# A graph layer in one kernel: edge sums in five single-group places a block, and the second normed form of the first sweep on ScalarE

### Which function is being tuned?

```python
xn = layernorm(x)                                            # no weights
x = x + segment_sum(edge_weight[:, None] * xn[dst], src)     # sums over edges
      + mix(xn)
x = x + ffn(layernorm(x))

def mix(fx):     # attention without a score matrix, 8 heads of 32, then an MLP of 1024
    x_mid = layernorm(fx, ln1_w, ln1_b) @ Wx.T + bx
    q, k, v = softmax(x_mid @ Wq.T, -1), softmax(x_mid @ Wk.T, -2), x_mid @ Wv.T   # k: over all nodes
    h = (q @ (k.T @ v)) @ Wo.T + bo + fx
    return gelu(layernorm(h, ln2_w, ln2_b) @ W1.T + b1) @ W2.T + b2 + h

def ffn(x):      # 8 experts, all used, weighted by a softmax of a router
    w = softmax(x @ Wr + br)
    h = relu(bn(x @ W1[e] + b1[e])); h = relu(bn(h @ W2[e] + b2[e]))
    return sum over e of w[:, e] * (h @ Wo[e] + bo[e])
```

### What was edited?

The third sweep now has 49 blocks instead of 52: a lead chunk of two blocks, eleven of four, and a last one of three. Each block has at least five groups; four of its five places hold one group without a loop, the fifth is a loop over what is left. There are 24 places in a chunk, six for each block, of which five are used. Two PSUM banks and two sets of selecting matrices are used in turn, and VectorE makes the four matrices of a group with two instructions over 4 x 128 columns. The gather's indices go through DRAM. In the first sweep one set of statistics serves both normed forms, and ScalarE makes the second straight from x. The biases of the second sweep are split into three bfloat16 parts, added by one product over three rows. Five sorting steps move between the first and the second sweep.

```diff
-HALF_AT = ((0, 0), (1, 0), (1, 1), (2, 1), (3, 0), (4, 0), (4, 1), (5, 1))
+SLOTS = 5
+PER_STEP = 6
-SORT_B_END = -(-(len(NET) - sum(SORT_A)) // SORT_B)
+SORT_AB = 5
+SORT_B_END = -(-(len(NET) - sum(SORT_A) - SORT_AB) // SORT_B)
-BLOCKS = CHUNKS * CT
+BLOCKS = TILES
+LEAD = 2
+TAIL_C = TILES - LEAD - (CHUNKS - 2) * CT
...
+        def groups_of(eng, starts, j, s_, group):
+            if s_ < SLOTS - 1:
+                group(starts[j] + s_, 0)
+            else:
+                with eng.Fori(starts[j] + s_, starts[j + 1]) as q:
+                    group(q, 1)
+        def places(nt_next):
+            blocks = CT if nt_next == CT else nt_next - 1
+            return [(e_, w_, j, s_) for e_ in range(EXP) for w_ in range(3) for j in range(blocks) for s_ in range(SLOTS)
+                    if j * PER_STEP + s_ == e_ * 3 + w_]
...
@@ ScalarE, first sweep
+            def norm(i):
+                act.wait_ge(ax_stats, i + 1)
+                nc.scalar.activation(sds[:, 0, :], mv[:, :, 1], ACT.Sqrt, bias=eps_ln[:, 0:1])
+                nc.scalar.activation(sds[:, 1, :], mv[:, :, 1], ACT.Sqrt, scale=1.0 + LN_EPS,
+                                     bias=eps_twice[:, 0:1]).then_inc(ax_sd, 1)
+            def norm_twice(i, b):
+                act.wait_ge(hn_scaled, i + 1)
+                if i:
+                    act.wait_ge(hn_T, i)
+                for j in range(CT):
+                    ins = nc.scalar.activation(hn[:, j, :], xa[b][:, j, :], ACT.Identity, scale=rstds[:, 1, j:j + 1],
+                                               bias=hn_shift[:, j:j + 1])
+                ins.then_inc(hn_ready, 1)
...
@@ TensorE, second sweep
-                    ins = mm(tile(0, j), ones[0:1, :], bo_row[0:1, :], start=False, stop=True)
+                    ins = mm(tile(0, j), bias_ones[:, :], bias_rows[:, 0, :], start=False, stop=True)
...
@@ TensorE, third sweep
-                with pe.Fori(a, z) as q:
+                def group(q, again):
+                    pe.wait_ge(rows_ready, q + 1)
+                    pe.wait_ge(select_ready, q + 1)
                     for t in range(GT):
-                        if t == 0:
-                            pe.wait_ge(rows_ready, (q + 1) * GT)
-                        pe.wait_ge(select_ready, q * GT + t + 1)
-                        mm(ps[:, 6, 0:D], select[:, t, :], ring[...]).then_inc(tiles_used, 1)
+                        ins = mm(sums, select[:, buf[1], t, :], ring[...])
+                    ins.then_inc(groups_used, 1)
+                groups_of(pe, starts, j, s_, group)
...
@@ VectorE, first sweep
             def norm(i, b, it, sort=0):
...
-                normalize(xa_n[b], xa[b], CT, mv, sd, rstd).then_inc(axn, 1)
-                v.wait_ge(axn, i + 1)
-                row_stats(xa_n[b], CT, stats, mv, ax_stats)
-                sort_steps(sort)
-                v.wait_ge(ax_sd, 2 * i + 2)
-            def norm_end(i, b):
-                normalize(hn, xa_n[b], CT, mv, sd, rstd).then_inc(hn_ready, 1)
+                link(V.reciprocal(rstds[:, :, :], sds[:, :, :]))
+                V.scalar_tensor_tensor(out=hn_shift[:, :], in0=mv[:, :, 0], scalar=-1.0, in1=rstds[:, 1, :],
+                                       op0=ALU.mult, op1=ALU.mult).then_inc(hn_scaled, 1)
+                for j in range(CT):
+                    ins = V.tensor_scalar(xa_n[b][:, j, :], xa[b][:, j, :], mv[:, j, 0:1], rstds[:, 0, j:j + 1], ALU.subtract, ALU.mult)
+                ins.then_inc(axn, 1)
...
@@ VectorE, third sweep
-                with v.Fori(a, z) as q:
-                    for t in range(GT):
-                        if t % 2 == 0:
-                            v.wait_ge(tiles_used, q * GT + t + 2)
-                        V.tensor_scalar(select[:, t, :], iota[:, :], row_of[:, bass.ds(q * GT + t, 1)],
-                                        recs[:, bass.ds(q, 1), 1, t], ALU.is_equal, ALU.mult).then_inc(select_ready, 1)
+                def group(q, again):
+                    v.wait_ge(groups_used, q + (1 + again))
+                    V.tensor_tensor(hots, iota[:, :].unsqueeze(1).to_broadcast([P, GT, P]),
+                                    row_of[:, bass.ds(q * GT, GT)].unsqueeze(2).to_broadcast([P, GT, P]),
+                                    ALU.is_equal).then_inc(hots_made, 1)
+                    v.wait_ge(hots_made, q + 1)
+                    V.tensor_tensor(hots, hots, w, ALU.mult).then_inc(select_ready, 1)
```

More of the change, by code:

```diff
@@ L43 @@
 LAST_EC = E - (P - 1) * EC
-BLOCKS = CHUNKS * CT
+BLOCKS = TILES
+LEAD = 2
+TAIL_C = TILES - LEAD - (CHUNKS - 2) * CT
+C_LOOPED = (CHUNKS - 3) // 2
+assert LEAD * P >= MIN_W and 0 < TAIL_C <= CT and CHUNKS - 3 == 2 * C_LOOPED
 UNIT = 4
@@ L184, in build @@
             gT = mb("gT", [P, HM, CW])
+            bias_in, bias_of = mb("bias_in", [BIAS_PARTS, 2, D]), mb("bias_of", [BIAS_PARTS, 2, D])
+            bias_part = [mb(f"bias_part{q}", [BIAS_PARTS, 2, D], BF16) for q in range(BIAS_PARTS)]
+            bias_rows = mb("bias_rows", [BIAS_PARTS, 2, D], BF16)
+            bias_ones = mb("bias_ones", [BIAS_PARTS, P], BF16)
             ekT = gT[:, 0:2, :]
@@ L296, in ahead, with c_ahead, block_no, c_rows @@
             last(FULL, 0, FULL // 2)
[L298 to L302, removed]
+        def c_ahead(eng, first, step, last):
+            first()
+            step(0, 0, LEAD, CT)
+            with eng.Fori(0, C_LOOPED) as it:
+                for q in (0, 1):
+                    step(it * 2 + (1 + q), 1 - q, CT, CT)
+            step(CHUNKS - 2, (CHUNKS - 2) % 2, CT, TAIL_C)
+            last(CHUNKS - 1, (CHUNKS - 1) % 2, TAIL_C)
+        def block_no(i, k):
+            return k if isinstance(i, int) and i == 0 else i * CT + (LEAD - CT + k)
+        def c_rows(a, i, nt):
+            return a[bass.ds(block_no(i, 0) * P, nt * P), :].rearrange("(t p) d -> p t d", p=P)
+        idx_parts = ((x1[0], 0, HEAD_T), (x1[1], HEAD_T, MID_T), (cx, MID_T, TT))
+        assert max(z - a for _, a, z in idx_parts) <= CT * D
+        def block_starts(eng, n0, n):
+            return [eng.value_load(group_i[0:1, bass.ds(n0 + q, 1)], min_val=0, max_val=MAX_GROUPS) for q in range(n)]
+        def groups_of(eng, starts, j, s_, group):
[8 more added lines that the diff above has]
+                    if j * PER_STEP + s_ == e_ * 3 + w_]
         block = ctx.enter_context(nc.Block())
@@ L363, in gather_round @@
             def gather_round(r, first):
[L364 to L375, removed]
+                for g in range(IN_RING):
+                    pool.wait_ge(idx_staged[g], (r + 1) * 16)
+                    if not first:
+                        pool.wait_ge(groups_used, r * IN_RING + (g + 1 - IN_RING + 2))
+                    pool.sem_inc(pool_go, 1)
+                    for t in range(GT):
+                        pool.indirect_dma_start(
+                            ring[:, g * GT + t, :], None, xn_rows,
+                            bass.IndirectOffsetOnAxis(ap=gather_idx[:, g, t:t + 1], axis=0)).then_inc(gathered[g], 16)
             gather_round(0, True)
@@ L421, in _ @@
                 sp.dma_start(recs[:, a // UNIT:z // UNIT, :, :].rearrange("p t a u -> p (t a u)"), tab[:, a * 2:z * 2]).then_inc(s_, 16)
-            sp.wait_ge(idx_ready, 1)
+            for n_, (tmp, a, z) in enumerate(idx_parts):
+                sp.wait_ge(idx_ready, n_ + 1)
+                sp.dma_start(idx_rows[:, a:z], tmp[:, :, :].rearrange("p t d -> p (t d)")[:, 0:z - a].bitcast(U32)).then_inc(idx_stored, 16)
+                if n_ == 0:
+                    sp.wait_ge(idx_stored, 16)
+                    for g in range(IN_RING):
+                        sp.dma_start(gather_idx[:, g, :], idx_rows[:, g * GT:(g + 1) * GT]).then_inc(idx_staged[g], 16)
             rounds = sp.value_load(rounds_i[0:1, 0:1], min_val=2, max_val=MAX_ROUNDS)
-            for half in (0, 1):
-                sp.dma_start(gather_idx[:, half, :], idx[:, half * HALF:(half + 1) * HALF]).then_inc(idx_staged[half], 16)
-            sp.wait_ge(idx_ready, 2)
+            sp.wait_ge(idx_stored, 16 * len(idx_parts))
             with sp.Fori(0, rounds) as r:
[L429 to L437, removed]
+                for g in range(IN_RING):
+                    sp.wait_ge(gathered[g], (r + 1) * (16 * GT))
+                    sp.sem_inc(rows_ready, 1)
+                    sp.dma_start(gather_idx[:, g, :], idx_rows[:, bass.ds((r + 1) * RING + g * GT, GT)]).then_inc(idx_staged[g], 16)
+            for g in range(IN_RING):
+                sp.wait_ge(idx_staged[g], (rounds + 1) * 16)
                 sp.sem_inc(pool_go, 1)
@@ L560, in a_step @@
                     h_evac(i + 1)
+                if norms and i + 3 < CHUNKS:
+                    act.dma_start(xa[1 - b][:, :, :], x_rows(x, i + 3)).then_inc(ax[1 - b], 16)
                 act.wait_ge(ek_T, i + 1)
@@ L635, in b_first @@
             def b_first():
-                for part in (q_exps, q_evac, y_sqrt, y_evac):
-                    part(0, 0)
+                q_exps(0, 0)
```

(199 more changed lines are left out.)

225 lines of the change are left out of this document (111 added, 114 removed).

### Where does the old version spend its time?

How to read it: one execution, slowest core, us unless ns; L and a number is a source line. 1 busy time by engine, 2 the same in 40 slices (tenths; PEclk the granted TensorE clock), 3 DMA queues, 4 the chain that set the end, 5 groups by cost and what they waited for, 6 DMA issues and landing times.

```text
span 2511.0 us, 36984 instructions
## 1 busy us (share of the span) xinstructions
PE 2159.2 (86%) x10197; PEld 1638.0 (65%) x10198; DVE 1343.9 (54%) x3284; ACT 1034.4 (41%) x1622; POOL 1329.6 (53%) x1356
## 2 busy tenths in 40 slices
PE   1666659999999945899999999899999899989998
PEld 1444436666666623677777777777777777777777
DVE  7888736663233224455555555555555555555555
ACT  4555525443333320334434443444344434343446
POOL 4930000005777767575757565666666575757540
PEclk9888859999999967899999999999999999999999
DMA  4222111112231133333333333333333333433370
GB/s 134 80 80 74 52 51 43 58 42 70 69 98 59 56 109 105 87 103 89 101 87 102 92 94 93 94 99 87 100 87 108 88 98 87 106 89 99 90 65 11
DMA packets 138299, 209.45 MB, mean 83 GB/s; under 512 B 47548, under 2 KB 101168, under 8 KB 138032
## 3 DMA queue, kind: packets, MB, share of 16 engines
q0 software_dynamic: 55840, 133.15, 20.6%
q10 hardware_dynamic: 57228, 66.83, 8.2%
q1 hardware_dynamic: 25092, 7.73, 1.4%
HBM read 177.88 MB, written 29.21 MB: 82 GB/s over the span
## 4 chain that ended last, share of the span: by engine, by line
PE 46%; POOL 16%; issue 13%; DVE 11%; ACT 8%; DMA 3%; DVEq 2%; ACTq 0%; POOLq 0%; SPq 0%
PE ps L928 15%; POOL edge_table L355 9%; POOL ring L372 7%; PE ps L958 4%; PE ps L960 4%; PE ps L959 3%; PE ps L883 3%; DMA ring<-xn_rows,gather_idx 3%; ACT h_h L703 3%; PE ps L984 3%; PE ps L985 2%; PE ps L986 2%; ACT whole L702 2%; PE ps L806 2%; PE ps L875 1%
## 5 line engine op out<-in xcount | busy, mean ns | idle before, releaser
L372 POOL DMA_INDIRECT ring<-xn_rows,gather_idx x1008 | 991.3, 983 | 560.2 <-issue 289.7
L702 ACT ACTIVATE whole<-ps,bn_t,bn_s 128x512 f32<-128x512 f32 (+1 forms) x416 | 320.2, 770 | 809.1 <-PE ps L960 690.3
L928 PE MATMUL ps<-ring,select 128*128 x2000 | 511.3, 406 | 115.6 <-SPq L431 64.2
L928 PEld LDWEIGHTS ps<-ring,select 128*128 128x128 f32 x2000 | 374.9, 198 | 235.3 <-issue 182.4
L355 POOL DMA_INDIRECT edge_table<-units,adr x233 | 229.0, 983 | 505.3 <-DVE adr L1195 431.9
L1365 DVE TENSOR_SCALAR select<-iota,row_of,recs 128x128 f32<-128x128 f32 x1000 | 297.2, 357 | 255.8 <-PE ps L928 186.5
L1411 DVE TENSOR_TENSOR h_l<-whole,h_h 128x512 fp32r<-128x512 f32 (+1 forms) x416 | 272.6, 673 | 204.3 <-ACT h_h L703 203.0
L703 ACT ACTIVATE h_h<-ps,bn_t,bn_s 128x512 fp32r<-128x512 f32 (+1 forms) x416 | 317.6, 763 | 0.0
L1404 DVE SCALAR_TENSOR_TENSOR x<-ps,rt,x 128x256 f32<-128x256 f32 x392 | 163.1, 477 | 163.1 <-PE ps L986 156.6
L984 PE MATMUL ps<-ew_h,h_h 128*128 128x256 f32 x784 | 231.2, 295 | 4.7 <-DVE x L1404 4.7
L985 PE MATMUL ps<-ew_l,h_h 128*128 128x256 f32 x784 | 220.9, 282 | 0.0
(11 more groups left out here) (217 smaller groups left out, 2897.4 us busy)
## 6 DMA issues: line engine op xcount, KB each, us to landing
ring<-xn_rows,gather_idx POOLq DMA_INDIRECT x1008, 2.8
xa<-in_x ACTq DMA_DIRECT2D x26, 512.0 KB, 3.7
xn_rows<-xa_n ACTq DMA_DIRECT2D x13, 512.0 KB, 3.8
xmid<-xmT ACTq DMA_DIRECT2D x13, 512.0 KB, 2.7
xmT<-xmid ACTq DMA_DIRECT2D x13, 512.0 KB, 6.2
xa_n<-xn_rows ACTq DMA_DIRECT2D x13, 512.0 KB, 6.3
cx<-xm_rows ACTq DMA_DIRECT2D x13, 512.0 KB, 4.7
xm_rows<-xa ACTq DMA_DIRECT2D x12, 512.0 KB, 3.5
```

The source lines that it names most:

```text
L372: pool.indirect_dma_start(ring[:, j, :], None, xn_rows, bass.IndirectOffsetOnAxis(ap=gather_idx[:, half, j % HALF:j % HALF + 1], axis=0),) ...
L702: nc.scalar.activation(whole[:, half, 0:w], src_, func, **k)
L928: mm(ps[:, 6, 0:D], select[:, t, :], ring[:, bass.ds((q % (RING // GT)) * GT + t, 1), :], start=False, stop=False).then_inc(tiles_used, 1)
```

### How long did it take before?

| | us |
|---|---|
| median of 3 runs | 2511.89 (2511.82 to 2512.85) |
| profiled execution | 2513.11 |
| its span in the trace | 2511.0 |

### Faster or slower?

Faster: a run takes 7.3% less time than it did.

The kernel after the change takes 2327.02 us (median of 4 runs, 2323.63 to 2333.38); the kernel before takes 2511.86 us beside it. The ratio is 0.9268, with a 95% interval of 0.9247 to 0.9289. The span of the profiled execution goes from 2511.0 to 2321.9 us.

A forecast was written before the change was run, and what follows sets the result against it. The prediction took VectorE to bound the first sweep and TensorE the second and third. Its terms, 2512 - 45 + 8 - 32 - 50 - 20 - 25, came to about 2348 us; it stated 2345 us, between 2295 and 2400.

The forecast's parts named there:

- VectorE paces the first sweep: First sweep: VectorE, busy 226 of 310 us, sets chunk length; moving second statistics and normalizing off it saves 45 us.
- five sorting steps cost 8: Between first and second sweep: the sorting steps put there give back 8 us.
- TensorE paces the second sweep: Second sweep: TensorE busy 493 of 520 us; bfloat16 bias products save 2.8 us a chunk, some 32 us.
- The scatter starts earlier and stops being the limit: Second sweep's end: scatter, ending at 883 us before, starts one chunk earlier; third sweep begins about 70 us earlier.
- half of the 6.4% idle time goes: Third sweep: single groups in five places, with half the loops, win back about half TensorE's idle time, some 50 us.
- Six padding groups, half a padded chunk and a shorter lead give 45 us: Third sweep: less padding saves about 20 us; the two-block lead, partly held back by GpSimd's gathers, some 25 us.
- It could be slower if each single place made TensorE wait 1 us: Third sweep: waits at 245 groups, with sort steps stretching the sweeps, would give about 2530 us; chance of slower 0.03.

### Why was the prediction right?

The forecast was 2345 us, between 2295 and 2400; the kernel takes 2327. All three sweeps became shorter, as was said, by 32, 45 and 112 us in the profiled executions. The largest part is the third sweep, 1618.3 to 1506.4 us, and its main cause is the even places: one group of four tiles at a time between the experts' products, 114.7 us a chunk instead of 123.0. The kernel with its groups put back into clumps of two and three took 2491.2 us, and 2369.3 us with a third set of selecting matrices and no loop; the kernel with the old selection in the new places took 2321.4 us, and with all twenty places made into loops 2327.4 us. So in single places neither the loops nor the grain of the selection matter, and clumps cost at least half of the 8.4 us that were won in a chunk. The other half is explained from the traces alone.

Point by point:

- *VectorE paces the first sweep; taking statistics and a scaling from it gives 45 us, and five sorting steps cost 8.* The stretch up to the MLP's first product became 32 us shorter, against 37 forecast. With the norms alone put back the kernel took 2353.7 us, 27 us more. The mechanism was right; the norms were put too high (3 us in each of 13 chunks are 39 us, not 45, and 27 were measured), and no run shows the 8 us of the sorting steps.
- *TensorE paces the second sweep; bias products in bfloat16 give 32 us.* With float32 biases alone put back the kernel took 2364.8 us, 38 us more. A float32 bias took 0.62 us to the next product, the bfloat16 one takes 0.21, 0.41 us less where 0.36 was reckoned.
- *The scatter starts earlier and stops being the limit; the third sweep begins about 70 us earlier.* It begins 77 us earlier, at 815.5 us. The scatter ends near 801 us and the MLP's last store leaves at 804.5, so the two limits now lie together.
- *In the third sweep half of the 6.4% idle time goes, some 50 us, since there are half as many loops and each group has its own place.* This is the step that failed, in its size and in half of its cause. Loops were not what TensorE waited at: sixteen more entries a chunk cost 0.5 us at most. TensorE waited for selections and for rows, 6.5 us a chunk, and 5.6 of that went. Half blocks had been crowded into two thirds of a chunk, where neither the gather nor the selection had time to spare (so the traces read; with clumps of two and three at even distances and three sets of matrices TensorE waited for selections alone). On top, TensorE's busy time fell by 3.6 us a chunk, which the forecast did not have: a group of eight products takes 1.73 us now, and took 1.89 in a train of three. That is not because it stands alone, for in trains of three without a loop a group took 1.73 us as well; the cause stays open. In eleven chunks 8.4 us are 92 us, not 50.
- *Six padding groups, half a padded chunk and a shorter lead give 45 us.* This was too much: what is left of the third sweep's 112 us beside eleven chunks of 8.4 is 20 us. GpSimd does hold the lead back, as was said: 159 gathers fill 160 of the 214 us before the second chunk of experts, where TensorE is busy 142 and waits 38 for rows.
- *It could be slower if each single place made TensorE wait 1 us.* The waits for selections and rows in ten chunks, two hundred groups, are 8.6 us together.

The errors in the third sweep, 42 us too little and 25 too much, partly cancel, and that is luck. With 5 us too much in the first sweep and 13 too little in the second, the terms come to 164 us where the profiled executions differ by 189, 25 us too little. Against the median the stated 2345 us is 18 us too long, for it was put 3 us under its sum and the profiled executions differ by 4 us more than the medians.

### What carries over to other kernels?

Work that needs a steady feed from a slower engine belongs in even, small pieces between the consumer's other work. By the trace of the kernel before, a producer that is fast enough on average comes late when its consumer takes everything in two thirds of the period and nothing in the last. Before blaming loops, make everything a loop: one run showed that entries to loops were not what TensorE waited at, where an argument from unexplained idle time had said so. It says nothing of a loop around several groups, so the run should have the shape that is blamed. And a change of buffer counts has to be tried together with the order of use: two sets of selecting matrices suffice for single groups, and for clumps a third, with the last loop gone, was worth 122 us.

### What did the runs show of the hardware?

- A wait of 2 us on TensorE can cost more than itself. In the kernel with clumps of two and three groups and two sets of matrices, after 2 us without a product, 512 columns took 0.43 us instead of 0.23 for a few products, and the granted clock of that stretch of 8.5 us was 0.80: part of it ran at the lower of the two levels, 1.2 GHz, until products had run again. It is not so after every such wait. In the same run, behind one of 2 us that ends at 1306.8 us, the products ran at full speed at once:

```profile
1306.53 0.29 issue
1306.82 1.99 PE ps L996 x8
...
1309.45 0.23 PE ps L1029
```

  Over 1130 us that kernel's clock was 0.95, where the kernel with even places has 1.00. Its chunk was 17 us longer, and waiting for selections makes 10.6 us of that; a twentieth of a chunk of 131.7 us is 6.6 us, an estimate of what the clock cost that covers the rest.
- Loops of one iteration were all but free here: sixteen more entries a chunk, on TensorE and VectorE, made a chunk of 114.7 us 0.5 us longer, as much as kernels with the same third sweep differ by.
- Eight products of a float32 group took 1.73 us between reduced-float32 products of 512 columns, both alone and in a train of three without a loop, and 1.89 us each in a train of three inside a loop with a semaphore for each matrix. Neither trace shows a wait in these trains; which of the two differences matters was not tried.
